# A graph block on 8 cores: the split of u's block 4, the loads of q and the steps of the layer norm placed anew

**Trace summary.** How to read it: one execution, slowest core, us unless ns; L and a number is a source line. 1 busy time by engine, 2 the same in 40 slices (tenths; PEclk the granted TensorE clock), 3 DMA queues, 4 the chain that set the end, 5 groups by cost and what they waited for, 6 DMA issues and landing times.

```text
span 358.8 us, 9541 instructions; the slowest of 8 cores (356.4 to 358.8 us)
## 1 busy us (share of the span) xinstructions
PE 337.8 (94%) x3729; PEld 284.5 (79%) x3729; DVE 287.8 (80%) x660; ACT 315.3 (88%) x563; POOL 299.9 (84%) x259
## 2 busy tenths in 40 slices
PE   6756999999999999999999999999999999999995
PEld 2234798878888887888889787888988787898994
DVE  2879788888988888888988888898988887878511
ACT  1676999999999999999999999999999999979623
POOL 2663998999998998999999998999999899969601
PEclk9987999999999999999999999999999999999999
DMA  3755864737568484747558474838656460413031
GB/s 83 285 91 160 133 151 99 138 116 153 143 110 203 73 214 70 146 126 138 166 85 226 74 146 124 154 126 124 184 83 170 69 126 2 101 34 55 8 61 58
DMA packets 29134, 43.11 MB, mean 120 GB/s; under 512 B 3232, under 2 KB 21024, under 8 KB 29088
## 3 DMA queue, kind: packets, MB, share of 16 engines
q0 software_dynamic: 4320, 15.73, 28.6%
q1 hardware_dynamic: 24624, 26.68, 25.5%
q10 hardware_dynamic: 144, 0.09, 0.1%
HBM read 16.40 MB, written 26.08 MB: 118 GB/s over the span
## 4 chain that ended last, share of the span: by engine, by line
PE 86%; DVE 3%; DMA 3%; POOL 2%; ACT 2%; issue 2%; SPq 1%; POOLq 0%; DVEq 0%
PE zpsums L394 25%; PE energy L363 14%; PE zpsums L390 10%; PE zpsums L392 9%; PE zpsums L391 9%; PE bank_a L457 4%; PE bank_a L449 2%; PE bank_b L439 2%; PE bank_b L440 2%; PE bank_b L441 2%; PE bank_a L450 2%; PE bank_a L451 2%; DMA q_sta<-q_kept 2%; DMA first_sb<-in_first 1%; PE bank_b L416 1%
## 5 line engine op out<-in xcount | busy, mean ns | idle before, releaser
L587 DVE TENSOR_SCALAR_CACHE_REDUCE energy<-energy,nbeta 128x1024 f32<-128x1024 f32 x126 | 161.6, 1283 | 21.7 <-PE energy L363 21.7
L994 POOL TENSOR_TENSOR prob_pair<-wide,prob_pair 128x1024 bf16<-128x1024 f32 x75 | 159.4, 2138 | 9.6 <-ACT prob_pair L812 6.8
L390 PE MATMUL zpsums<-ut_hi,prob_pair 128*128 128x129 f16 x595 | 108.9, 222 | 2.8 <-issue 2.7
L391 PE MATMUL zpsums<-ut_lo,prob_pair 128*128 128x129 bf16 x595 | 108.9, 219 | 0.0
L392 PE MATMUL zpsums<-ut_hi,prob_pair 128*128 128x129 f16 x595 | 108.9, 220 | 0.0
L394 PEld LDWEIGHTS zpsums<-ut,prob 128*128 128x128 f32 x762 | 100.5, 191 | 9.9
L394 PE MATMUL zpsums<-ut,prob 128*128 128x129 f32 x762 | 108.3, 277 | 0.0
L800 ACT ACTIVATE wide<-energy,nbias_up 128x1024 f32<-128x1024 f32 x75 | 83.5, 1113 | 7.1 <-DVE nbias_up L592 6.0
L363 PE MATMUL energy<-q_mov,q_sta 128*128 128x512 f16 x252 | 75.8, 384 | 6.8 <-ACT prob L800 2.8
L812 ACT ACTIVATE prob_pair<-wide 128x1024 f16<-128x1024 f32 x60 | 63.6, 1060 | 0.1
L390 PEld LDWEIGHTS zpsums<-ut_hi,prob_pair 128*128 128x128 f16 x595 | 57.9, 97 | 6.2 <-issue 4.5
(11 more groups left out here) (168 smaller groups left out, 518.4 us busy)
## 6 DMA issues: line engine op xcount, KB each, us to landing
x_sb<-in_x SPq DMA_DIRECT2D x15, 512.0 KB, 5.7
out_y<-x_sb SPq DMA_DIRECT2D x15, 512.0 KB, 6.5
out_y<-hid POOLq DMA_DIRECT2D x15, 512.0 KB, 5.7
out_y<-act_t POOLq DMA_DIRECT2D x15, 512.0 KB, 5.9
q_mov<-q_kept SPq DMA_DIRECT2D x60, 64.0 KB, 4.0
q_sta<-q_kept SPq DMA_DIRECT2D x60, 64.0 KB, 3.7
q_kept<-q_parts SPq DMA_DIRECT2D x15, 128.0 KB, 2.4
x_sb<-in_x SPq DMA_DIRECT2D x2, 256.0 KB, 5.1
```

What stands on the lines that cost most here:

```text
L390: pe.matmul(z, hi, ut_hi[:, b % 2, n, :], start=(n == first), stop=False)
L391: pe.matmul(z, hi, ut_lo[:, b % 2, n, :], start=False, stop=False)
L587: lowest = dve.tensor_scalar(e_block(b, k)[:, :], e_block(b, k)[:, :], nbeta[:, :], None, ALU.mult, ALU.min, accum_out=nbias[:, k:k + 1])
L994: pool.tensor_tensor(prob_lo(b, n), wide[:, n, :], prob_hi(b, n), ALU.subtract).then_inc(pool_lo_done, 1)
```

**Timings so far.**

- time, median of 3: 362.54 us (361.35 to 362.95)
- profiled execution: 360.57 us, span of its slowest core 358.8 us (other cores from 356.4)
- PE busy: 337.8 us (94%)
- ACT busy: 315.3 us (88%)
- POOL busy: 299.9 us (84%)
- DVE busy: 287.8 us (80%)

**Computes.**

```python
h = jnp.maximum(layernorm(x), 0.0)               # x (128, 128, 1024), normed over the last axis
# per batch b, C = 128 channels, N = 1024 positions, wv = wt = adj, q of C // 4 = 32 rows
q      = wq @ h                                  # x_q and x_k have the same weights
energy = q.T @ q                                 # (N, N)
attn   = softmax(energy, axis=-1)
attn   = attn / (1e-9 + attn.sum(axis=1, keepdims=True))    # by the sums of the columns
x_v    = wv @ h + bv
x_r    = x_v @ attn
t      = batch_norm(wt @ (h - x_r) + bt)         # fixed mean, variance, gamma, beta
out    = x + h + relu(t)
```

**Patch.**

- In `scale_u(b, 1)` GpSimd scales block 4 alone first (own semaphore), then blocks 5 to 7. ScalarE takes the high part of block 4 between the two forms of `hidden`, no longer behind both. The low part of block 4 goes from VectorE to GpSimd (`low_fifth_ut`), that of blocks 0 to 3 stays on VectorE.
- The factor 2^SHIFT, which ScalarE and VectorE applied in the split, goes into the inverse of the row sums (a multiplication behind the reciprocal, for both halves); the scaling of the plain rows' sums is dropped.
- Layer norm from batch 3 on: VectorE adds epsilon and makes the bias, GpSimd takes only the power.
- q is loaded by five DMAs instead of eight; its hi and lo rows alternate on the partitions instead of standing in groups, in the same pairs for the product.
- Another order: `project_u(c, 0)` stands behind `energies(c, 5)`, `project_u(c, 1)` and `transform(c - 1, 0)` behind `energies(c, 7)`, `attend(c - 1, 5)` ahead of it, with the lists of the other engines to match.

The declarations of semaphores are left out of the diff.

```diff
...
@@ -305,15 +308,20 @@
                 kept = q_kept[b % 2]
                 sp.wait_ge(split_done, b)
                 if b >= 3:
-                    sp.wait_ge(q_moved, 8 * 16 * (b - 2))
+                    sp.wait_ge(q_moved, 5 * 16 * (b - 2))
                 sp.dma_start(kept.rearrange("j d a n -> (j d) a n"), q_parts[:, b % 2, :, :]).then_inc(q_stored, 16)
                 if b >= 3:
                     sp.wait_ge(energy_done, T * (b - 1))
                 sp.wait_ge(q_stored, 16 * b)
-                for tile, parts in ((q_mov, (0, 0, 1, 1)), (q_sta, (0, 1, 0, 1))):
-                    for group, part in enumerate(parts):
-                        sp.dma_start(tile[group * D:(group + 1) * D, b % 2, :].rearrange("d (j n) -> d j n", j=4),
-                                     kept[:, :, part, :].rearrange("j d n -> d j n")).then_inc(q_moved, 16)
+                def load(rows, source):
+                    sp.dma_start(rows[:, b % 2, :].rearrange("d (j n) -> d j n", j=4), source).then_inc(q_moved, 16)
+
+                both = kept.rearrange("j d a n -> (d a) j n")
+                load(q_sta[0:2 * D], both)
+                load(q_mov[0:2 * D], both)
+                load(q_sta[2 * D:P], both)
+                for part in range(2):
+                    load(q_mov[2 * D + 1 - part:P:2], kept[:, :, part, :].rearrange("j d n -> d j n"))
 
             def copy_x(b):
                 sp.wait_ge(x_in[b % SLOTS], 16 * (b // SLOTS + 1))
@@ -350,7 +358,7 @@
             def energies(b, k):
 
                 if b and k == 0:
-                    pe.wait_ge(q_moved, 8 * 16 * b)
+                    pe.wait_ge(q_moved, 5 * 16 * b)
                 elif k == 0:
                     pe.wait_ge(mov_done, 2)
                     pe.wait_ge(sta_done, 2)
@@ -383,7 +391,7 @@
                     if split(b, n):
                         if m == 0 and n % HB == 0:
                             pe.wait_ge(ut_hi_done, PARTS * (b - 1) + n // HB + 1)
-                            pe.wait_ge(ut_lo_done, PARTS * (b - 1) + n // HB + 1)
+                            pe.wait_ge(fifth_lo_done if n else ut_lo_done, b)
                         if m == 0:
                             pe.wait_ge(*lo_written(b, n))
                         hi, lo = prob_hi(b, n)[:, cols], prob_lo(b, n)[:, cols]
@@ -527,16 +535,16 @@
                     transform(c - 2, 1)
                 energies(c, 3)
                 attend(c - 1, 2)
-                project_u(c, 0)
                 energies(c, 4)
                 attend(c - 1, 3)
                 energies(c, 5)
+                project_u(c, 0)
                 attend(c - 1, 4)
                 energies(c, 6)
+                attend(c - 1, 5)
+                energies(c, 7)
+                project_u(c, 1)
                 transform(c - 1, 0)
-                project_u(c, 1)
-                energies(c, 7)
-                attend(c - 1, 5)
                 attend(c - 1, 6)
 
 
@@ -580,6 +588,14 @@
                 if b:
                     dve.wait_ge(norm_done, b)
                 dve.bn_aggr(mv[:, :], stat[:, :, :]).then_inc(stats_done, 1)
+                if b >= 3:
+                    dve.wait_ge(stats_done, b + 1)
+                    dve.tensor_scalar(veps[:, :], mv[:, 1:2], NORM_EPS, None, ALU.add).then_inc(veps_done, 1)
+
+            def norm_bias(b):
+                dve.wait_ge(norm_step, b + 4)
+                dve.tensor_scalar(norm[:, b % 2, 1:2], mv[:, 0:1], norm[:, b % 2, 0:1], -1.0, ALU.mult,
+                                  ALU.mult).then_inc(norm_done, 1)
 
             def row_max(b, k, meanwhile=None):
                 dve.wait_ge(energy_done, T * b + k + 1)
@@ -609,13 +625,15 @@
             def invert_rowsum(b, g):
                 blocks = slice(g * HB, (g + 1) * HB)
                 dve.wait_ge(prob_done, T * b + (g + 1) * HB)
-                if b and g:
-
-                    plain = rowsum[:, b % 2, SPLIT:T]
-                    dve.tensor_scalar(plain, plain, 2.0 ** -SHIFT, None, ALU.mult).then_inc(down_done, 1)
-                    dve.wait_ge(down_done, b)
-                dve.reciprocal(ut[:, b % 2, blocks, P:W], rowsum[:, b % 2, blocks].rearrange("p (t a) -> p t a", a=1)
-                               ).then_inc(inv_done, 1)
+                inverse = ut[:, b % 2, blocks, P:W]
+                sums = rowsum[:, b % 2, blocks].rearrange("p (t a) -> p t a", a=1)
+                if b == 0:
+                    dve.reciprocal(inverse, sums).then_inc(inv_done, 1)
+                else:
+
+                    dve.reciprocal(inverse, sums).then_inc(row_inv_done, 1)
+                    dve.wait_ge(row_inv_done, 2 * (b - 1) + g + 1)
+                    dve.tensor_scalar(inverse, inverse, 2.0 ** SHIFT, None, ALU.mult).then_inc(inv_done, 1)
 
             def add_c(b, g):
                 dve.wait_ge(u_done, 2 * b + g + 1)
@@ -628,11 +646,10 @@
                                          c_scaled[:, None, :].to_broadcast([P, HB, P]),
                                          ALU.mult, ALU.add).then_inc(u_raw_done, 1)
 
-            def low_ut(b, g):
-                blocks = split_half(g)
-                dve.wait_ge(ut_hi_done, PARTS * (b - 1) + g + 1)
-                dve.scalar_tensor_tensor(ut_lo[:, b % 2, blocks, :], ut[:, b % 2, blocks, :], 2.0 ** SHIFT,
-                                         ut_hi[:, b % 2, blocks, :], ALU.mult, ALU.subtract).then_inc(ut_lo_done, 1)
+            def low_ut(b):
+                dve.wait_ge(ut_hi_done, PARTS * (b - 1) + 1)
+                dve.tensor_tensor(ut_lo[:, b % 2, 0:HB, :], ut[:, b % 2, 0:HB, :], ut_hi[:, b % 2, 0:HB, :],
+                                  ALU.subtract).then_inc(ut_lo_done, 1)
 
             def limit_u():
                 dve.wait_ge(limit_ready, 1)
@@ -740,35 +757,34 @@
             for c in range(1, B):
                 if has(c + 2):
                     both_stats(c + 2)
+                    aggregate(c + 2)
                 if has(c - 2):
                     invert_rowsum(c - 1, 1)
-                    low_ut(c - 1, 0)
+                    low_ut(c - 1)
                 row_max(c, 0)
                 if has(c - 2):
-                    low_ut(c - 1, 1)
                     invert_colsum(c - 2, T - 2)
                 row_max(c, 1)
+                invert_colsum(c - 1, 0)
                 row_max(c, 2)
-                invert_colsum(c - 1, 0)
                 if has(c + 1):
                     split_q(c + 1)
+                if has(c + 2):
+                    norm_bias(c + 2)
                 row_max(c, 3)
-                if has(c + 2):
-                    aggregate(c + 2)
-                add_c(c, 0)
                 row_max(c, 4)
-                invert_rowsum(c, 0)
                 invert_colsum(c - 1, 2)
                 row_max(c, 5)
+                invert_rowsum(c, 0)
+                add_c(c, 0)
                 row_max(c, 6)
+                invert_colsum(c - 1, 4)
+                row_max(c, 7)
                 add_c(c, 1)
-                row_max(c, 7)
-                invert_colsum(c - 1, 4)
 
 
             invert_rowsum(LAST, 1)
-            low_ut(LAST, 0)
-            low_ut(LAST, 1)
+            low_ut(LAST)
             invert_colsum(LAST - 1, T - 2)
             for m in range(0, T - 2, 2):
                 invert_colsum(LAST, m)
@@ -813,9 +829,9 @@
 
             def high_ut(b, g):
                 blocks = split_half(g)
-                act.wait_ge(ut_done, 2 * b + g + 1)
-                act.activation(ut_hi[:, b % 2, blocks, :], ut[:, b % 2, blocks, :], ACT.Copy,
-                               scale=2.0 ** SHIFT).then_inc(ut_hi_done, 1)
+                act.wait_ge(*((fifth_ut_done, b) if g else (ut_done, 2 * b + 1)))
+                act.activation(ut_hi[:, b % 2, blocks, :], ut[:, b % 2, blocks, :],
+                               ACT.Copy).then_inc(ut_hi_done, 1)
 
             def hidden_f32(b):
                 act.wait_ge(norm_done, b + 1)
@@ -887,9 +903,10 @@
             for c in range(1, B):
                 if has(c + 1):
                     hidden_f32(c + 1)
-                    hidden_high(c + 1)
                 if has(c - 2):
                     high_ut(c - 1, 1)
+                if has(c + 1):
+                    hidden_high(c + 1)
                 softmax(c, 0)
                 if has(c - 2):
                     scale_z(c - 2, T - 2)
@@ -897,21 +914,21 @@
                 softmax(c, 1)
                 if has(c + 1):
                     high_q(c + 1)
+                scale_z(c - 1, 0)
+                softmax(c, 2)
                 high_prob(c, 1)
-                softmax(c, 2)
+                softmax(c, 3)
                 if has(c - 2):
                     relu(c - 2, 1)
-                softmax(c, 3)
-                scale_z(c - 1, 0)
+                softmax(c, 4)
                 high_prob(c, 3)
-                softmax(c, 4)
                 scale_z(c - 1, 2)
                 softmax(c, 5)
                 high_prob(c, 4)
                 softmax(c, 6)
```

(38 more changed lines are left out.)

**Predicted.** TensorE was taken to bound the kernel inside the passes. Closing most of its wait for block 4, less some given back by ScalarE, was 14 x 0.25 = 3.5 us: 362.5 - 3.5 = 359.0 us, range 355.5 to 363.0.

**After the run.** Run time went up by 2.9%.

The changed kernel takes 372.38 us (371.07 to 373.16); in the same comparison the kernel before takes 362.11 us. The ratio is 1.029, with a 95% interval of 1.0264 to 1.0316: slower by about 10 us, where 359.0 was forecast.

The account below looks back on a forecast made before the run.

Parts of the forecast that it names:

- Block 4's gap: TensorE's wait before attend's first matmul of u's block 4: about 0.4 us a pass, at most 5.6, most closes.
- the start, the tail and the five loads of q are off this path: Kernel start, end and q's loads were taken to lie outside the path to attend's block 4; no time was assigned.
- the rival named: ScalarE waits in order for block 4, delaying hid_hi and project_q: 0.2 us more in 14 passes, 365.5 us; slower 0.13.

Follow-up runs that it names:

- The short chain by itself: Kernel before with only block 4's product first, its high part ahead of hid_hi, its low part on GpSimd, 2^SHIFT in the inverse: 368.42 us, ratio 1.0196.

**Why the prediction was wrong.**

**The main cause.** The change made the passage of q through DRAM what ends last in a pass. The energies of a pass need the q that the pass before projected, split, stored and loaded, so this passage and TensorE's work run around the same loop, and the longer of the two sets the pass. Before the change the last load of q landed 10.9 us behind the issue of the store (mean of 12 passes) and was wanted at 11.5. After it, the load lands at 12.6 and is wanted at 11.8, and in nine of the twelve passes TensorE waits for it. A pass is 21.0 us in the mean instead of 20.3. The new order sends the 512 KB accumulation of relu's result 4.1 us behind the store of q instead of 1.7, right at its loads. With that accumulation cut to 16 of its 1024 columns (the output then lacks the rest), and all order and waits kept, the loads landed in 2.9 to 3.4 us instead of 4.1 to 5.7, and the kernel took 361.34 us, a ratio of 1.0005 to the kernel before, where the change as it stands has 1.029. The cut takes away more than the change brought, since the kernel before sent this accumulation too: it shows that the traffic costs the time, and how much of that is its place is told below.

**Block 4's gap (predicted: about 0.4 us a pass, at most 5.6, most of it to go).** Right, and a little more than was taken for the sum. In the changed kernel the gap is gone, and a pass without a wait takes 19.90 us at best where it took 20.33. Over 13 passes that would be 5.6 us; four passes that are 0.2 to 0.3 us longer take about 1 us of it back. So the gain was there and was lost behind it.

**The step that failed: "the start, the tail and the five loads of q are off this path".** It holds for the five loads as a form. Alone, on the kernel before, they took 361.21 us, ratio 1.0001, and with the eight loads put back the changed kernel still took 370.68. It does not hold for the moment at which they land: the prediction put the passage of q at nothing without asking what it had to spare, and that was 0.6 us in the mean and nothing in three of twelve passes. The profile before showed it. Its one wait of 0.53 us for q stood in the list, and the store, the loads and the next energies stood in the timeline. Two things made the landing 1.7 us later. The store lands 3.35 us behind its issue instead of 2.7, as the accumulation of hid goes out 3.1 us ahead of it in the mean instead of 3.8; with that accumulation moved away, the store landed in 1.7 us in the median. And the loads take 9.15 us from the first issue to the last landing instead of 8.1, now that the accumulation of relu's result meets them. That TensorE's pass is 0.43 us shorter took nothing by itself: the store goes out earlier in it, and TensorE wants q 0.3 us later behind the store than before.

**The new order (predicted: nothing, it had no term).** It carries about half of the slowdown. With relu and its accumulation sent 1.4 us earlier, and VectorE's multiplication by 2^SHIFT split into columns so that nothing else stood in the way, the kernel took 366.32 us, ratio 1.0144. The columns without the earlier accumulation took 370.56, ratio 1.0272, with an interval of 1.0186 to 1.0358, so the half is rough. What the other half is made of is not separated: the accumulation of hid is one part by the trace, but sending it behind the loads made things worse (378.21 us), as then both accumulations, the loads of x and those of q were in flight together and all landed late. Whether the place of hid alone would do was not shown, and the kernel before was not run with relu's accumulation sent as late as in the changed one.

**The short chain by itself (predicted for it: the whole gain).** Not even it brings time here. Alone on the kernel before it took 368.42 us, ratio 1.0196, and with the multiplication in columns 361.83, ratio 1.0031. In both, passes of 19.9 us occur, and waits for q give them back. There the loads are as quick as before, and it is the store that lands later, in 3.6 to 3.7 us instead of 2.7: with the old order too, the accumulation of hid goes out closer ahead of it (2.8 to 3.0 us instead of 3.8). The 6.6 us between the two runs are the multiplication, which the prediction did not count: one instruction on 4 columns, 0.76 us in the mean in that kernel and up to 2.1 where it held up ScalarE.

**ScalarE (the rival named: it waits for block 4, hid_hi comes late, project_q waits 0.2 us a pass longer than the old gap).** It appears in part: in three passes at the full clock project_q ends 0.2 to 0.3 us later (4.85 to 4.90 us behind a pass's second energies, against 4.63 in the others). In none is it as long as the old gap of 0.43 us. The time ended on the slower side that the rival foresaw, but for another reason. (Its price of 0.2 us in 14 passes makes 365.3 us, not the 365.5 that was written.)

**The tail (predicted: untouched).** It is 2.1 us longer: 41.6 us from the last pass's second energies to the end, against 39.5. The last exponential ends later in the new order, and the multiplication takes 1.04 us behind GpSimd, so the first matmul of the last batch's attend waits (timelines of VectorE and of PE after):

```profile
347.62 0.18 DVE L634 RECIPROCAL ut<-rowsum 128x4 f32<-128x4 f32 x1 [0.77 <-ACT prob L816]
347.83 1.04 DVE L636 TENSOR_SCALAR ut<-ut 128x4 f32<-128x4 f32 x1
348.78 0.69 DVE L651 TENSOR_TENSOR ut_lo<-ut,ut_hi 128x516 bf16<-128x516 f32 x1
...
349.72 0.22 PE L398 MATMUL zpsums<-ut_hi,prob_pair 128*128 128x129 f16 x1 [0.80 <-DVE ut_lo L651]
```

The difference on the slowest core: 8.9 us in the 13 passes, 2.1 in the tail, 0.5 in the start, 11.5 of the 11.6 us between the spans of 358.8 and 370.4.

**What to carry to other kernels.**

Before a wait of the bounding engine is priced, list every chain that closes around the same loop, through DRAM too, with the time at which each is ready and at which it is wanted: the least of these margins, here 0.6 us in the mean and none in three passes of twelve, limits what any shortening can give. The time at which a result is wanted is read from a pass that did not wait for it, and a landing by the single transfer that came last, not by the median of its group. A list of calls that moves an engine's DMA issue by two microseconds is a change to the DMA engines' schedule, and belongs in the sum beside the transfers that it will then meet. An instruction of a few columns is priced by what it has to wait for, not by its size.

**What the runs showed of the hardware.**

**VectorE's small multiplication waits for GpSimd.** The 128x4 multiplication in SBUF took 0.17 us at least and 2.55 at most, 1.05 in the mean, and where it was long it ended with GpSimd's running subtraction; as four of 128x1 it took 0.147 us each and never over 0.16, with 72 of the 120 wholly inside a running instruction of GpSimd. The kernel before had such an instruction too, its 128x3 scaling of the plain rows' sums, with 0.52 us in the mean and 1.03 at most. The Trainium skill, page "SBUF — State Buffer", section "SBUF: two separate sides", says that a port pair shared by VectorE and GpSimd is locked for a whole instruction, for some forms of VectorE's operations. The 2.03 us that ended within 0.03 us of the subtraction agree. In these runs three and four columns waited in this way, and one column never did.

**An accumulation from GpSimd's queue holds up loads from SyncE's.** The loads of q landed in 4.1 to 5.7 us beside the accumulation of relu's result and in 2.9 to 3.4 without. The Trainium skill, page "DMA: Bandwidth & Descriptors", section "Issuing engines are not separate DMA queues", says that DMAs from different engines run on the same 16 DMA engines and interleave; these landing times agree.

**A long wait costs the clock as well.** Behind the wait of 2.39 us that ended at 203.18 the granted clock fell for a while to the lower level, 1.2 GHz (windows after the change: length, busy us of PE, PEld, DVE, ACT, POOL, then granted clock, DMA share, GB/s):

```profile
200.00:203.00 3.00, 0.79 (x14) 0.61 (x11) 2.48 (x7) 3.00 (x7) 2.89 (x3) 1.00 1.10 318
203.00:206.00 3.00, 2.83 (x24) 2.62 (x25) 1.51 (x3) 1.34 (x3) 3.00 (x5) 0.70 0.22 90
206.00:209.00 3.00, 3.00 (x27) 2.43 (x26) 1.89 (x5) 2.79 (x6) 1.63 (x3) 0.73 0.33 33
209.00:212.00 3.00, 3.00 (x39) 2.04 (x39) 1.38 (x3) 1.52 (x5) 2.09 (x1) 1.00 0.78 142
```

TensorE was busy 0.79 of the 3 us ahead of 203. By the granted clock, 0.30 and 0.27 of 3 us each were lost, 1.7 us, beside the wait itself. The shorter waits of this core behind the first pass left the clock at 1.00.
